# Batch 3's attention turned by VectorE and placed by transfers, its energies a batch sooner, one weight third rounded in the first FFN batch

### What does this kernel compute?

```python
# x [4,512,512]; ctx [4,512,256]
q = einsum('bnc,dc->bnd', ctx, Wq) + bq      # d = 128
k = einsum('bnc,dc->bnd', ctx, Wk) + bk
attention = softmax(einsum('bnd,bmd->bnm', q, k), -1)
x = x + einsum('bln,bmn->blm', layernorm(x), attention)
h = layernorm(x)                             # weights 512x1536, 1536x512
gate = silu((h @ fp8(gate_w)) * gate_scale)
up = (h @ fp8(up_w)) * up_scale
x = x + ((gate * up) @ fp8(down_w)) * down_scale
```

### What was edited?

Batch 3's energies come behind the third mix of batch 1. Its queries are stored in another order of rows, and its attention, kept in the space of the landed contexts, is turned by VectorE in 32x32 squares (`turn_attn`) and placed by 16 transfers (`place_attn`), ahead of the 16 of the first `place_rows`. TensorE no longer transposes it; ScalarE no longer copies it from PSUM. The mixes of batches 2 and 3 stand in one row, in other banks. Order and place of the weight thirds, of the statistics and of the hT halves' buffers change with it: thirds 10 and 11 are rounded within the first two steps of the first FFN batch.

```diff
-        hT_hi = sb("hT_hi", [P, 2 * KT, L], F16)
-        hT_lo = sb("hT_lo", [P, 2 * KT, L], F16)
+        last_attn = ctxT[:, LT:2 * LT, :]
+        hT = sb("hT", [P, 2, KT * L], F32)
+        halves = [hT[:, i, :].bitcast(F16).rearrange("p (m k l) -> p m k l", m=2, k=KT) for i in range(2)]
+        hT_hi, hT_lo = [[h[:, m, :, :] for h in halves] for m in range(2)]
+        turned_attn = hT[:, 0, :].rearrange("p (j t c) -> p j t c", t=LT, c=32)
+        last_attnT = hT[:, 1, :].rearrange("p (k n) -> p k n", k=NT)
...
-        t_bank = bank[4:6] + bank[0:2]
-        e_bank = t_bank
-        mix_bank = [[bank[2], bank[3], bank[2], bank[3]]] * (NB - 1) + [[bank[2], bank[3], bank[6], bank[7]]]
+        e_bank = bank[4:6] + bank[0:2]
+        t_bank = [e_bank, e_bank, [bank[6], bank[7], bank[2], bank[6]]]
+        mix_bank = [[bank[2], bank[3], bank[2], bank[3]]] * 2 + [[bank[7], bank[3], bank[2], bank[6]]] * 2
...
+            def place_attn():
+                sp.wait_ge(attn_turned, NT)
+                columns = turned_attn.rearrange("p (k g) t c -> p k g (t c)", g=4)
+                rows = last_attnT.rearrange("p k (i n) -> p k i n", n=P)
+                for i in range(4):
+                    for g in range(4):
+                        sp.dma_start(rows[32 * g:32 * (g + 1), :, i, :], columns[32 * i:32 * (i + 1), :, g, :]
+                                     ).then_inc(last_landed, 16)
...
             load_weights(10)
+            load_weights(11)
             load_xT(3)
             load_column(5)
-            for t in range(11, 14):
-                load_weights(t)
+            load_weights(12)
+            place_attn()
             place_rows(0)
-            for t in range(14, 3 * NJ):
+            for t in range(13, 3 * NJ):
...
+            ln_factors(3, 0)
             round_weights(8)
-            ln_factors(3, 0)
...
+            def turn_attn():
+                for n in range(NT):
+                    dve.wait_ge(attn_done, (NB - 1) * NT + n + 1)
+                    nc.vector.transpose(turned_attn[:, :, n, :], last_attn[:, n, :].rearrange("p (j c) -> p j c", c=32)
+                                        ).then_inc(attn_turned, 1)
             def turn_rows(b):
+                if b == 0:
+                    dve.wait_ge(attn_turned, NT)
...
-            for b in range(NB - 1):
+            for b in range(2):
...
-                if b == NB - 2:
-                    turn_rows(0)
                 x1_rows(b, 2)
             last = NB - 1
-            x1_rows(last - 1, 3)
+            for n in range(NT):
+                energy_max(last, n)
+            add_magic(6)
+            for n in range(NT):
+                invert_sum(last, n)
+            subtract_magic(6)
+            x1_rows(1, 3)
+            turn_attn()
+            x1_rows(2, 0)
+            turn_rows(0)
+            x1_rows(2, 1)
+            x_parts(last)
+            x_statistics(last)
+            x1_rows(2, 2)
+            magic_numbers(8)
+            round_weights(7)
+            x1_rows(2, 3)
             bound_products()
-            magic_numbers(11)
+            magic_numbers(9)
             x1_rows(last, 0)
             round_weights(9)
-            scale_products()
-            magic_numbers(12)
-            round_weights(10)
-            x1_rows(last, 1)
-            magic_numbers(13)
             for k in range(KT):
                 copy_hT_lo(0, k)
+            scale_products()
+            x1_rows(last, 1)
+            magic_numbers(10)
+            magic_numbers(11)
...
             def weights_beside(n):
                 if n == 0:
+                    round_weights(10)
+                    magic_numbers(12)
+                elif n == 1:
                     round_weights(11)
+                    magic_numbers(13)
+                elif n == 2:
                     magic_numbers(14)
-                elif n == 1:
                     add_magic(12)
-                elif n == 2:
+                elif n == 3:
                     subtract_magic(12)
+                elif n == 4:
+                    round_weights(13)
                     magic_numbers(15)
-                elif n == 3:
-                    round_weights(13)
-                elif n == 4:
+                elif n == 5:
+                    round_weights(14)
                     magic_numbers(16)
-                    round_weights(14)
-                elif n == 5:
+                elif n == 6:
                     magic_numbers(17)
+                elif n == 7:
                     round_weights(15)
-                elif n == 7:
+                elif n == 8:
                     round_weights(16)
-                elif n == 8:
+                elif n == 9:
                     round_weights(17)
...
-                        if n in (1, 2):
-                            h_parts(b + 1, 2 * (n - 1))
-                            h_parts(b + 1, 2 * (n - 1) + 1)
+                        if n in (2, 3):
+                            h_parts(b + 1, 2 * (n - 2))
+                            h_parts(b + 1, 2 * (n - 2) + 1)
                         if n == 3:
...
-                        if n in (9, 10):
-                            copy_hT_lo(b + 1, 2 * (n - 9))
-                            copy_hT_lo(b + 1, 2 * (n - 9) + 1)
+                        if n == 10:
+                            for k in range(KT):
+                                copy_hT_lo(b + 1, k)
...
+                if b == NB - 1 and i == 0:
+                    dst, src = by_rows(dst), src.rearrange("p (i t c) -> p i t c", i=4, t=LT)
...
+                    if b == 0:
+                        act.wait_ge(last_landed, 16 * 16)
...
-                if b == NB - 2:
-                    for l in range(LT):
-                        layernorm(0, l)
-                if b + 2 < NB:
-                    if b:
-                        copy_qk(b + 2, 0)
-                    copy_qk(b + 2, 1)
+                if b:
+                    copy_qk(3, 0)
+                copy_qk(b + 2, 1)
                 for c in range(2 * b, 2 * b + 2):
                     square_column(c)
+            for n in range(NT):
+                exponentials(3, n)
+            normalise(3, 0)
+            normalise(3, 1)
             for k in range(NT):
-                copy_attnT(NB - 1, k)
-            shift_weights(10)
-            shift_weights(11)
-            shift_weights(12)
+                copy_attnT(2, k)
+            normalise(3, 2)
+            normalise(3, 3)
+            for l in range(LT):
+                layernorm(0, l)
+            shift_weights(7)
+            square_column(4)
+            square_column(5)
+            shift_weights(8)
+            shift_weights(9)
             for k in range(KT):
                 copy_hT_hi(0, k)
             scale_down(0)
             act.wait_ge(spare_done, 1)
             nc.scalar.activation(spare[:], minus_half[:], ACT.Silu).then_inc(spare_done, 1)
+            shift_weights(10)
+            shift_weights(11)
...
             def weights_beside(n):
                 if n == 0:
-                    shift_weights(13)
                     scale_down(1)
                 elif n == 1:
+                    shift_weights(12)
+                    scale_down(2)
+                elif n == 2:
+                    shift_weights(13)
+                elif n == 3:
                     shift_weights(14)
-                elif n == 2:
-                    scale_down(2)
-                elif n == 3:
-                    shift_weights(15)
                 elif n == 4:
                     scale_down(3)
                 elif n == 5:
+                    shift_weights(15)
+                elif n == 6:
                     shift_weights(16)
-                elif n == 6:
+                    scale_down(4)
+                elif n == 7:
                     shift_weights(17)
-                    scale_down(4)
                 elif n == 10:
                     scale_down(5)
...
+                    if b == NB - 1:
+                        pe.wait_ge(exp_done, (b - 1) * NT + (n + 1))
+                    elif b:
...
+                if b == 2:
+                    pe.wait_ge(qk_done, 2 * NB)
+                    pe.wait_ge(x1_done, LT + 3)
                 for k in range(NT):
+                    if b == 2 and k == 3:
+                        pe.wait_ge(attnT_done, b * NT + 1)
...
+                if b == 2 and l == 0:
+                    pe.wait_ge(attnT_done, b * NT + 2)
+                elif b == 2 and l == 1:
+                    pe.wait_ge(x1_done, 2 * LT)
+                elif b == NB - 1:
+                    pe.wait_ge(x1_done, (b - 1) * LT + l + 1)
+                elif b * LT + l >= 2 and b < 2:
                     pe.wait_ge(x1_done, b * LT + l - 1)
-                if b == NB - 1 and l >= 2:
-                    pe.wait_ge(qk_done, 2 * NB - 2 + l - 1)
+                if b == NB - 1 and l == 0:
+                    pe.wait_ge(last_landed, 16 * 16)
...
-            for b in range(NB):
```

(71 more changed lines are left out.)

### What does the profiler show before the change?

The page is one execution under the profiler, slowest core; times in us unless marked ns, Lnnn a source line. Parts: engine busy times, 40 slices in busy tenths (PEclk is TensorE's granted clock), DMA queues, the critical chain, the costliest instruction groups (busy, mean ns, idle before and its releaser), DMA issues.

```text
span 349.4 us, 4301 instructions
## 1 busy us (share of the span) xinstructions
PE 341.5 (98%) x1398; PEld 158.9 (45%) x1421; DVE 214.2 (61%) x340; ACT 179.4 (51%) x270; POOL 133.9 (38%) x95
## 2 busy tenths in 40 slices
PE   8999999999999999999999999999999999999994
PEld 4454544545444444444444444444444444444441
DVE  0599897897978888646546546663653453233235
ACT  2568875697556663533467455445823323332230
POOL 1066644631000100205059825614993039970003
PEclk9999999999999999999999999999999999999999
DMA  7999695932602002200000230000013002520003
GB/s 238 425 416 411 271 401 200 360 106 68 204 29 62 0 0 59 61 0 0 2 0 1 48 74 0 1 0 0 0 38 82 2 0 90 190 80 0 0 2 120
DMA packets 17869, 35.30 MB, mean 101 GB/s; under 512 B 2112, under 2 KB 10560, under 8 KB 16064
## 3 DMA queue, kind: packets, MB, share of 16 engines
q1 hardware_dynamic: 17712, 34.89, 28.0%
q10 hardware_dynamic: 144, 0.26, 0.2%
HBM read 26.75 MB, written 4.19 MB: 89 GB/s over the span
## 4 chain that ended last, share of the span: by engine, by line
PE 94%; DVE 4%; issue 1%; POOL 0%; POOLq 0%; DVEq 0%
PE bank L945 24%; PE bank L946 24%; PE bank L902 13%; PE bank L955 12%; PE bank L954 11%; PE bank L871 4%; PE bank L881 4%; PE bank L888 2%; PE bank L908 1%; DVE attnT L671 1%; DVE ctxT L481 1%; DVE part L402 1%; DVE x_all L474 1%; DVE attnT L676 1%; DVE magic L431 0%
## 5 line engine op out<-in xcount | busy, mean ns | idle before, releaser
L595 DVE SCALAR_TENSOR_TENSOR attn<-bank,scales,attn 128x512 f32<-128x512 f32 x48 | 36.0, 750 | 79.2 <-PE bank L946 76.7
L945 PE MATMUL bank<-hT_hi,gate_q 128*128 128x512 f16 x192 | 72.8, 379 | 0.0
L946 PE MATMUL bank<-hT_lo,gate_q 128*128 128x512 f16 x192 | 72.8, 379 | 0.0
L945 PE MATMUL bank<-hT_hi,up_q 128*128 128x512 f16 x192 | 72.8, 379 | 0.0
L946 PE MATMUL bank<-hT_lo,up_q 128*128 128x512 f16 x192 | 72.8, 379 | 0.0
L814 ACT ACTIVATE f_hi<-attn 128x512 f16<-128x512 f32 x47 | 29.6, 630 | 83.0 <-DVE attn L595 83.0
L955 PE MATMUL bank<-down_q,f_lo 128*128 (+1 forms) x184 | 69.7, 379 | 1.0
L954 PE MATMUL bank<-down_q,f_hi 128*128 (+1 forms) x169 | 64.1, 379 | 0.2
L600 DVE TENSOR_TENSOR f_lo<-attn,f_hi 128x512 f16<-128x512 f32 x47 | 45.0, 957 | 30.6 <-ACT f_hi L814 30.6
L902 PE MATMUL bank<-attnT,xT 128*128 128x512 f32 x128 | 56.5, 593 | 0.1
L811 ACT ACTIVATE attn<-bank,scales 128x512 f32<-128x512 f32 x48 | 32.7, 681 | 45.4 <-PE bank L946 45.4
(11 more groups left out here) (87 smaller groups left out, 382.8 us busy)
## 6 DMA issues: line engine op xcount, KB each, us to landing
raw<-in_w_all SPq DMA_DIRECT2D x18, 512.0 KB, 7.8
column<-in_w_cols SPq DMA_DIRECT2D x6, 1024.0 KB, 10.4
x_all<-in_x_rows SPq DMA_DIRECT2D x4, 1024.0 KB, 11.9
xT<-in_x_cols SPq DMA_DIRECT2D x4, 1024.0 KB, 8.2
ctxT<-ctxT SPq DMA_DIRECT2D x64, 64.0 KB, 2.0
out_x<-x_all SPq DMA_DIRECT2D x12, 256.0 KB, 2.0
ctxT<-in_ctx_cols SPq DMA_DIRECT2D x7, 256.0 KB, 5.7
out_x<-attnT SPq DMA_DIRECT2D x4, 256.0 KB, 2.0
```

Source lines behind the costliest of these rows:

```text
L595: nc.vector.scalar_tensor_tensor(fused[:, q, :], gu_bank[q][1][:], col(scales, j * 2 + (IT + q)), silu[:, q, :], ALU.mult, ALU.mult).then_ ...
L945: mm(dst[:], lhsT, hT_hi[:, (b % 2) * KT + k, :], start=(k == 0), stop=False)
L946: t = mm(dst[:], lhsT, hT_lo[:, (b % 2) * KT + k, :], start=False, stop=(k == KT - 1))
```

### What were the times without the change?

| what | before |
|---|---|
| median of 3 runs (lowest to highest) | 351.56 us (350.39 to 352.13) |
| the profiled execution, time and span | 351.21 us, 349.4 us |
| granted TensorE clock, mean | 0.998 |
| busy TensorE, VectorE, ScalarE, GpSimd | 98%, 61%, 51%, 38% |
| transposes of attention on TensorE, 64 | 7.6 us busy |
| turning of four rows on VectorE | 2.48 us |

### What was expected?

TensorE was taken to bound the kernel; of at most 2.0 us won by removing the transposes, waits on the serial transfer chain left about 0.2, giving 351.3 us, range 349.5 to 353.3.

### Faster or slower?

Change in run time: +0.26%.

The change takes 351.91 us as the median of 14 runs (350.93 to 352.38), the kernel before 350.83 us in as many (350.39 to 352.13). The ratio is 1.0026, 95% interval 1.0015 to 1.0036: about 0.9 us slower (the two medians lie 1.08 us apart). The prediction was 351.3 us, a shade faster than the 351.56 us known then from three runs; the time lies in its range, the sign is wrong.

What follows compares the result with a forecast made beforehand.

Steps and rivals of the forecast that it cites:

- TensorE's gain would be held by the chain: Batch 3's energies to first FFN down matmuls: serial transfers on SyncE's queue hold back most of TensorE's 2.0 us.
- about 0.2 us of the 2.0 remain: First down matmul: predicted near 102.4 us instead of 102.67, leaving about 0.2 of the 2.0 us won.
- The chance of 0.56 for "within 0.5%": Whole kernel time: 0.56 for within 0.5% of before, 0.2 for faster and 0.24 for slower by more.
- the attention lands late on a queue that serves both sets: Batch 3's mixes: attention lands near 81 us, TensorE, ready near 80.1, waits about 0.9 us.
- the second set lands "little sooner" than before: Second set of transfers on SyncE's queue: lands near 91.3 us, against 92.2 before.
- the silu, behind the Silu table and two shifts, starts late: First silu on ScalarE: starts near 99.8 us instead of 97.47, behind the table load and two shifted thirds.
- the last x1 rows hold TensorE, by 0.5 us: First gate and up work: last x1 comes near 98.7 us, where TensorE wants it at 98.2.
- the first FFN batch doesn't stall: First FFN batch: full VectorE steps of 5.17 us match TensorE's 24 matmuls; two in a row tight, no stall.
- The alternative in which VectorE never catches up (353.8 us): Attention lands 2 us later, the second set slips, VectorE stays full in the first FFN steps: 353.8 us.

### Why was the prediction wrong in its sign and right in its mechanism?

**The main cause.** The change made the kernel 0.26% slower (351.91 us against 350.83, interval of the ratio 1.0015 to 1.0036) because it put a serial chain in the place of the transposes: two sets of 16 transfers on SyncE's queue, 69.45 to 90.76 us, the landing of hT (the turned rows of the second layernorm) near 92.17, and behind it VectorE and ScalarE in an order that ended the first f_lo only at 103.4. (f_hi and f_lo are the two 16-bit halves of gate times up that the down matmuls read.) TensorE won 2.03 us (before, batch 3's transposes began at 79.70 and the mixes behind them at 81.73) and waited for this chain at two places. Its mixes of batch 2 end near 80.35 us (13.77 us for 32 mixes, the pace of a run in which all 64 stand in one row) and those of batch 3 begin at 82.08, so 1.73 us went there. From the first gate matmul to the first down matmul it needed 7.64 us instead of 6.91: 0.73 us. With 0.07 us in batch 2's transposes, 1.82 us instead of 1.75, that is 2.53 us lost for 2.03 won.

**That TensorE's gain would be held by the chain: right, and shown.** With batch 3's mixes reading other data, and so not waiting for the attention, TensorE began the FFN at 93.69 instead of 95.89 us; yet the first down matmul stayed 11.35 us behind the hT copy (11.34 with the change), and the kernel took 351.53 us, ratio 1.0019. With only the order of VectorE's and ScalarE's work behind hT repaired it took 350.51 us, ratio 0.9995. With both it took 349.71 us, ratio 0.9970: only then is the change a gain.

**That about 0.2 us of the 2.0 remain: the step that failed.** The prediction set the first down matmul, at 102.4 us, against 102.67 us before, a gain of 0.27. Counted without the 0.54 us by which this execution started late, the down matmul came at 102.99 instead of 102.45 us, a loss of 0.54. Three terms of the sum were mis-sized:

- The row at 102.67 is the second matmul of its pair; the first, without a record, began at 102.45. That took 0.22 us of the forecast gain.
- hT came at 91.65 us instead of 91.3, 0.35 us late. From there to the first silu the forecast was 0.2 us too long.
- From the silu to the down matmul the forecast left 2.6 us (99.8 to 102.4) without a row for it; measured are 3.04 us (100.49 to 103.53), 0.44 us more. The trace of the kernel before already had 2.13 us from the start of the fusing at 99.30 to the end of the first f_lo, and the silu ahead of it adds 0.76:

```profile
100.74 0.69 DVE L600 TENSOR_TENSOR f_lo<-attn,f_hi 128x512 f16<-128x512 f32 x1 [0.69 <-ACT f_hi L814]
```

A forecast gain of 0.2 us, from terms that were each off by as much or more, gave no sign. The chance of 0.56 for "within 0.5%" was what could be said, and that is where the time fell.

**That the attention lands late on a queue that serves both sets: right, too small.** The prediction gave TensorE a wait of 0.9 us; the profile has 1.53 us idle, 1.73 us with the end of the last matmul. The mixes began 82.08 − 69.45 = 12.6 us behind the first issue, instead of the 11.8 us that were carried over from hT's set before. Of these 0.8 us 0.6 are the issuing: the first set took 11.01 us and not 10.38, as two of its first five transfers took 0.73 and 1.22 us where the others took 0.60. They stood at 69.45 to 73.37 us; the load of a weight column, issued at 65.32, landed only 6.9 us later. Whether the load is the reason no run shows: the first set took 10.57 to 11.13 us in each of the four profiles that have two sets, and a lone set sent from 72.54 us took 10.40. The other 0.2 us lie between the last issue's end and the first mix, 1.62 us where ScalarE's copy had begun after 1.43. The Trainium skill, page "DMA: Bandwidth & Descriptors", section "Anatomy of one DMA — SWDGE (gpsimd) path", gives a transfer a fixed cost of about 2.0 us, mostly its completion, for transfers that GpSimd issues; the trace has much the same for SyncE's, 2.01 us from the start of hT's last issue, at 90.16 us, to its landing.

**That the second set lands "little sooner" than before: wrong by 0.35 us.** Predicted 91.3 us, measured 92.19; 0.54 us of the difference is the later start of this execution. The first set's 0.63 us were in part made up for: without the late start the set began 0.2 us sooner than predicted, and the second set issued in 10.26 us instead of 10.38.

**That the silu, behind the Silu table and two shifts, starts late: right.** 99.8 us was predicted, 100.49 measured, 100.0 without the late start. Moving the scale products and one shift ahead, and the other shift behind the silu, cut 0.73 us, the whole loss between gate and down. The table alone is no loss: with the order repaired it ran at 94.80 us, beside TensorE's work.

**That the last x1 rows hold TensorE, by 0.5 us: right in kind, too large.** They ended at 99.50 us, and the first matmul that needs them all began at 99.56, 0.22 us behind its pace. This lies within the 0.73 us and adds nothing to it, as the down matmul waited longer, for f_lo.

**That the first FFN batch doesn't stall: right.** From the first down matmul to the last f_lo it took 238.49 us before and 238.62 after, although thirds 10 and 11 are both rounded there. The alternative in which VectorE never catches up (353.8 us) did not occur.

**What stays open.** The profiles account for 0.53 + 0.13 = 0.66 us of the 0.9 us, and the timing's interval, 0.5 to 1.3 us, covers that. The 0.13 us behind the first down matmul belong to the change: its profile and those of three of the four kernels made from it have 238.61 or 238.62 us there, and the fourth 0.38 us more. Which work they go to is not shown. Whether the start, 0.54 us later in this pair of profiles, has any part in the timing is not shown either.

### What carries over to other kernels?

Work that is taken off the bottleneck engine pays only if what replaces it arrives sooner than the engine wants it: count the replacement as a chain from its first input, with every transfer of a shared queue in line, before counting the work saved. When a queue gets a second set of transfers in front of an old one, the old one and all that waits for it move as well. So give VectorE and ScalarE their independent work (scale factors, shifts) while they wait for the landing, and put as little of it as possible between the landing and the first result that the bottleneck engine needs; here that was worth 0.73 us. When two late paths meet at one instruction, the later one hides the other: here the wait for the attention was worth 0.2 us alone and 0.9 us once the other path was repaired.

### What did the runs show of the hardware that was not expected?

**The start varied by more than the change.** Batch 1's transposes, ahead of all that was changed, began at 38.44 us before, and at 38.98, 37.58, 38.54, 37.78 and 37.99 us in the change and the four experiments. Milestones of two profiles should be counted from a common point behind the start.

**An add on VectorE took 3.38 us instead of 1.22.** In the kernel with the order repaired, the add of third 9 began while GpSimd ran its own rounding, and ended 1.07 us after GpSimd's instruction did (89.01 to 90.08). The timeline of that kernel:

```profile
86.31 2.70 POOL L380 TENSOR_TENSOR down_q<-magic,raw 128x1024 bf16<-128x1024 f32 x1
86.70 3.38 DVE L462 SCALAR_TENSOR_TENSOR raw<-magic,raw 128x1024 f32<-128x1024 f32 x1
```

The Trainium skill, page "SBUF — State Buffer", section "SBUF: two separate sides", says that a VectorE instruction with two SBUF inputs and a GpSimd instruction that reads SBUF lock each other out for the whole of an instruction. The rows agree: VectorE's record is about as long as GpSimd's rest (2.31 us) and its own 1.22 us together. Here it held up nothing that TensorE waited for: hT_lo, behind it on VectorE, still waited 0.22 us for ScalarE's hT copy. Where the attention's transfers were left out the hT copy came at 87.28 us, and the same add, 3.38 us long, was part of what kept hT_lo back until 91.39.
